# One PSUM ring of seven banks, an instruction order for each engine, and low keys made by GpSimd

## The edit

Three things change together. The scores lose their own banks: seven banks form one ring for scores and all else, a score chunk takes two neighbouring places and so does a pair of products for the maxima (M now counts pairs, `m` the takings by VectorE). PE, ScalarE, VectorE and GpSimd each get an order of their own. And ScalarE copies the whole keys with their bias from PSUM to SBUF (`kf`), which frees the bank; it then writes the rounded high part from that copy (`kh`), and GpSimd subtracts the high part from the copy (`kl`). To make room in SBUF some small tiles of the feed-forward part now lie inside the weight tiles that are done with, and F multiplies with the full 128 rows of a zeroed tile.

```diff
-TAKEN_BY_DVE = "kFMRQZWDBOHUY"
+TAKEN_BY_DVE = "FRQZWDBOHUY"
+TAKEN_BY_ACT = "TVXG"
+WIDTH = {"S": 2, "s": 2, "M": 2}
+NBANK = 7
-EVEN = order("""
-    own s0 T0 T1 D0 f0 M0 M1 M2 M3 S1 V0 O0 S2 T2 M4 M5 M6 M7 S3 rows S4 K0 k0 M8 M9 M10 M11 S5 V1 bias0
-    P0 S6 sum some F0 M12 M13 M14 M15 S7 V2 S8 K1 k1 rows1 M16 M17 M18 M19 S9 P1 bias1 S10 M20 M21 M22 M23
-    S11 neg K2 k2 R0 bias2 P2
-""")
+PE_EVEN = order("""
+    T0 T1 V0 M0 s0 f0 M1 S1 S2 M2 S3 M3 S4 S5 M4 S6 S7 M5 M6 P0 D0 K0 M7 S8 S9 M8 S10 M9 O0 S11 M10 M11 T2 K1 F0
+    V1 V2 K2 R0 P1 P2
+""")
+ACT_EVEN = order("""
+    T0 T1 V0 e0 e1 e2 e3 e4 e5 e6 e7 e8 e9 e10 e11 e12 e13 e14 e15 sum0 kf0 e16 e17 e18 e19 e20 e21 e22 kh0 e23
+    T2 kf1 kh1 kf2 V1 V2 kh2
+""")
+DVE_EVEN = order("""
+    own0 m0 m1 m2 m3 m4 m5 m6 m7 m8 m9 bias0 m10 m11 m12 m13 D0 m14 m15 m16 m17 m18 m19 O0 some0 bias1 m20 m21
+    m22 m23 F0 neg0 rows0 R0 rows1 bias2
+""")
+POOL_EVEN = order("""
+    kl0 q0 kl1 kl2
+""")
+PE_ODD = order("""
+    V0 T0 H0 s0 M0 f0 S1 S2 M1 S3 S4 M2 M3 G0 P0 M4 S5 M5 S6 S7 M6 S8 S9 M7 S10 S11 M8 M9 P1 P2 M10 M11 K0 U0 V1
+    T1 Y0 T2 D0 K1 F0 K2 R0 V2
+""")
+ACT_ODD = order("""
+    sum0 V0 T0 e0 e1 e2 e3 e4 e5 e6 e7 e8 e9 G0 e10 e11 e12 e13 e14 e15 e16 e17 e18 e19 e20 e21 e22 e23 kf0 kh0
+    T1 V1 T2 kf1 kh1 kf2 V2 kh2
+""")
+DVE_ODD = order("""
+    H0 own0 m0 m1 m2 m3 m4 m5 m6 m7 m8 m9 m10 m11 hid0 m12 m13 bias0 m14 m15 hid1 m16 some0 hid2 hid3 m17 bias1
+    m18 m19 m20 m21 U0 m22 m23 neg0 Y0 bias2 D0 R0 F0
+""")
...
-        left_bank = {"T": ctx_t_ready, "K": k_lo_ready, "F": q_flag_ready, "V": vals_ready,
+        left_bank = {"T": ctx_t_ready, "K": k_full_ready, "S": exp_done, "F": q_flag_ready, "V": vals_ready,
...
+            def low_keys(bt, n):
+
+                b, k, p = bt
+                at = slice(n * SEG, (n + 1) * SEG)
+                pool.wait_ge(k_hi_ready, NSEG * b + n + 1)
+                pool.tensor_tensor(k_lo[:, p, at], k_full[:, (p + n) % 2, :], k_hi[:, p, at].bitcast(F32), ALU.subtract)\
+                    .then_inc(k_lo_ready, 1)
...
+            def full_keys(slot, how, st):
+
+                n = slot[1]
+                b, k, p = later(st, AHEAD["kf"])
+                wait_bank_full(act, ("K", n, 0), how, st)
+                wait(act, k_lo_ready, NSEG * b + n - 1)
+                act.activation(k_full[:, (p + n) % 2, :], ps_p[:, BANK[how]["K", n, 0], 0:SEG], ACT.Identity,
+                               bias=bk_sb[:, 0:1]).then_inc(k_full_ready, 1)
+
+            def high_keys(slot, st):
+
+                n = slot[1]
+                b, k, p = later(st, AHEAD["kh"])
+                at = slice(n * SEG, (n + 1) * SEG)
+                act.wait_ge(k_full_ready, NSEG * b + n + 1)
+                wait(act, scores_ready, NC * (b - 2) + NG * (n + 1))
+                act.activation(k_hi[:, p, at], k_full[:, (p + n) % 2, :], ACT.Copy).then_inc(k_hi_ready, 1)
...
+            def maxima(slot, how, st):
...
+                for h in range(2):
+                    wait_bank_free(pe, ("M", n, h), how, st)
+                for h in range(2):
+                    rows = slice(SLOT * h, SLOT * (h + 1))
+                    pe.matmul(ps_p[0:MROWS, BANK[how]["M", n, h], 0:SEG],
+                              qry_hi[rows, p, 2 * r:2 * r + 2, :].rearrange("p a q -> p (a q)")[:, 0:MROWS],
+                              k_hi[rows, p, s * SEG:(s + 1) * SEG], start=True, stop=True)\
+                        .then_inc(bank_full[BANK[how]["M", n, h]], 1)
...
-            def open_score(bt, c):
+            def open_score(bt, c, how):
...
-                wait(pe, exp_done, 2 * (NC * b + c) - 1)
-                score(bt, c, 0, 3)
+                for h in range(2):
+                    wait_bank_free(pe, ("S", c, h), how, bt)
+                score(bt, c, how, 0, 3)
```

More of the change, by code:

```diff
@@ L42 @@
 AHEAD = {"T": 2, "K": 2, "F": 2, "V": 1, "M": 1, "R": 1, "D": -1,
-         "k": 2, "sum": 2, "some": 2, "bias": 2, "neg": 1, "own": -1}
+         "kf": 2, "kh": 2, "kl": 2, "sum": 2, "some": 2, "bias": 2, "q": 2, "m": 1, "neg": 1, "own": -1}
 OF_PAIR = "OHGUY"
 BANKED = "TKFVMRDOHGUYXQZWB"
-TAKEN_BY_DVE = "kFMRQZWDBOHUY"
-COUNT = {"T": 3, "K": 3, "F": 1, "V": 3, "M": NM, "R": 1, "D": 1}
+TAKEN_BY_DVE = "FRQZWDBOHUY"
+TAKEN_BY_ACT = "TVXG"
+COUNT = {"T": 3, "K": 3, "F": 1, "V": 3, "R": 1, "D": 1}
+WIDTH = {"S": 2, "s": 2, "M": 2}
+NBANK = 7
+NG = 4
+NP = NC
 def order(text):
@@ L56, in order @@
     return tokens
-EVEN = order("""
-    own s0 T0 T1 D0 f0 M0 M1 M2 M3 S1 V0 O0 S2 T2 M4 M5 M6 M7 S3 rows S4 K0 k0 M8 M9 M10 M11 S5 V1 bias0
-    P0 S6 sum some F0 M12 M13 M14 M15 S7 V2 S8 K1 k1 rows1 M16 M17 M18 M19 S9 P1 bias1 S10 M20 M21 M22 M23
-    S11 neg K2 k2 R0 bias2 P2
-""")
[L66 to L69, removed]
+PE_EVEN = order("""
+    T0 T1 V0 M0 s0 f0 M1 S1 S2 M2 S3 M3 S4 S5 M4 S6 S7 M5 M6 P0 D0 K0 M7 S8 S9 M8 S10 M9 O0 S11 M10 M11 T2 K1 F0
+    V1 V2 K2 R0 P1 P2
+""")
+ACT_EVEN = order("""
[21 more added lines that the diff above has]
+""")
+POOL_ODD = order("""
+    kl0 q0 kl1 kl2
 """)
@@ L86, in ahead_only, with passes @@
     return [slot for slot in base if AHEAD.get(slot[0], 0) in ahead]
[L89 to L102, removed]
+def passes(open_, lead, even, odd, tail, more_even, more_odd):
+    return {"open": order(open_), "lead": order(lead), "first_even": with_more(even, more_even, ahead=(0, 1, 2)),
+            "first_odd": with_more(odd, more_odd), "even": even, "odd": odd,
+            "last_even": ahead_only(even, (-1, 0, 1)), "last_odd": ahead_only(odd, (-1, 0)), "tail": order(tail)}
@@ new lines @@
+PE_PASS = passes(
+    "T0 T1 T2 X0 Q0 K0 K1 K2 F0",
+    "M0 M1 M2 T0 M3 T1 M4 T2 M5 K0 M6 K1 M7 K2 M8 V0 M9 V1 M10 F0 M11 V2 R0",
+    PE_EVEN, PE_ODD, "D0 O0 H0 G0 U0 Y0",
+    {"M2": "X1", "M4": "Q1", "M5": "B0", "M6": "X2", "M8": "Q2", "M9": "Z0"},
+    {"M3": "W0", "M4": "W1", "M5": "X3", "M7": "Q3"})
+ACT_PASS = passes(
+    "T0 T1 T2 X0 kf0 kh0 kf1 kh1 kf2 kh2 sum",
+    "T0 T1 T2 sum kf0 kh0 kf1 kh1 kf2 kh2 V0 V1 V2",
+    ACT_EVEN, ACT_ODD, "G0", {"e15": "abs X2", "e5": "X1"}, {"e11": "X3"})
@@ new lines @@
+DVE_PASS = passes(
+    "Q0 some F0 bias0 bias1 bias2",
+    " ".join(f"m{n}" for n in range(16)) + " some " + " ".join(f"m{n}" for n in range(16, 21))
+    + " F0 m21 m22 m23 neg R0 bias0 bias1 bias2",
+    DVE_EVEN, DVE_ODD, "own D0 O0 rows0 rows1 H0 hid0 hid1 hid2 hid3 U0 Y0",
+    {"m1": "norm1", "m7": "norm2", "m9": "Q1", "m11": "B0", "m17": "Q2", "m19": "Z0", "m21": "norm3"},
+    {"m7": "W0", "m9": "W1", "m15": "Q3"})
+POOL_PASS = passes("kl0 q0 kl1 kl2", "kl0 q0 kl1 kl2", POOL_EVEN, POOL_ODD, "", {}, {"%s%d" % POOL_ODD[0]: "fold"})
@@ L103, with bank_slots @@
 PREVIOUS = {"lead": "open", "first_even": "lead", "first_odd": "first_even", "even": "odd", "odd": "even",
             "last_even": "odd", "last_odd": "last_even", "tail": "last_odd"}
[L105 to L109, removed]
+def bank_slots(slots):
+    return [("S" if kind == "s" else kind, n, part) for kind, n in slots
+            if kind in BANKED or kind in WIDTH for part in range(WIDTH.get(kind, 1))]
+FLAT = {how: bank_slots(PE_PASS[how]) for how in PE_PASS}
@@ L116, in banks, with signalled @@
     return bank
-BANK = {how: banks(FLAT[how]) for how in PASS}
-def uses(how, bank):
-    return sum(b == bank for b in BANK[how].values())
+BANK = {how: banks(FLAT[how]) for how in FLAT}
+def signalled(how, bank):
+    return [s for s in FLAT[how] if BANK[how][s] == bank and s[0] != "S"]
 def fills_before(how, i, bank):
-    first = sum(uses(h, bank) for h in ("open", "lead", "first_even", "first_odd"))
-    body = uses("even", bank) + uses("odd", bank)
+    first = sum(len(signalled(h, bank)) for h in ("open", "lead", "first_even", "first_odd"))
+    body = len(signalled("even", bank)) + len(signalled("odd", bank))
     if how in ("even", "odd"):
-        return first + (i - 1) * body + (uses("even", bank) if how == "odd" else 0)
+        return first + (i - 1) * body + (len(signalled("even", bank)) if how == "odd" else 0)
     order = ["open", "lead", "first_even", "first_odd", None, "last_even", "last_odd", "tail"]
-    return sum((B // 2 - 2) * body if h is None else uses(h, bank) for h in order[:order.index(how)])
+    return sum((B // 2 - 2) * body if h is None else len(signalled(h, bank)) for h in order[:order.index(how)])
 def before(how, slot):
@@ L195, in xattn_ffn @@
         ctx_t = sb("ctx_t", [D, 2, SK])
+        k_full = sb("k_full", [D, 2, SEG])
         k_hi = sb("k_hi", [D, 2, SK], F32R)
@@ L217, in xattn_ffn @@
         attn = sb("attn", [128, 2, 2, SQ])
-        row_n = sb("row_n", [PAIR, 1, D])
-        row_scaled = sb("row_scaled", [PAIR, D])
-        row_q = sb("row_q", [PAIR, D], BF16)
+        row_n = w1_sb[0:PAIR, 0:1, :]
+        row_scaled = w1_sb[0:PAIR, 1, :]
+        row_q = w1_sb[0:PAIR, 2, :].bitcast(BF16)[:, 0:D]
         row_stat = sb("row_stat", [PAIR, 16])
@@ L225, in xattn_ffn @@
         hid_scaled = wtern[0:PAIR, 1, :]
```

(130 more changed lines are left out.)

31 lines of the change are left out of this document (6 added, 25 removed).

## The computation

```python
def xattn(query, key, value, mask, Wq, bq, Wk, bk, Wv, bv, Wo, bo):   # query: layernorm(x); key = value: ctx
    q, k, v = split_heads(query, Wq, bq), split_heads(key, Wk, bk), split_heads(value, Wv, bv)
    scores = jnp.einsum('bhqd,bhkd->bhqk', q, k) / jnp.sqrt(8.0)
    scores = jnp.where(mask == 0, -1e9, scores)            # mask [32, 1, 56, 1500]
    probs = jax.nn.softmax(scores, axis=-1)
    out = jnp.einsum('bhqk,bhkd->bhqd', probs, v)          # heads joined again: [32, 56, 128]
    return out @ Wo + bo
x = x + xattn(layernorm(x), ctx, ctx, mask, ...)           # ctx [32, 1500, 128]
x = x + bitlinear(gelu(bitlinear(layernorm(x), w1)), w2)   # bitlinear: both operands rounded
```

## Where the time went without the edit

| what | value |
|---|---|
| median of three runs | 1424.34 us |
| the profiled execution: time, span | 1425.48 us, 1423.7 us |
| TensorE (PE) busy, share of the span | 1134.3 us, 80% |
| VectorE (DVE) busy | 801.5 us, 56% |
| ScalarE (ACT) busy | 646.3 us, 45% |
| GpSimd (POOL) busy | 111.2 us, 8% |
| mean granted clock of TensorE | 0.911 |
| chain that ended last, by engine | PE 56%, DVE 19%, ACT 13%, issue 10% |

### One profiled run, no edit

The page is one execution under the profiler, slowest core; times in us unless marked ns, Lnnn a source line. Parts: engine busy times, 40 slices in busy tenths (PEclk is TensorE's granted clock), DMA queues, the critical chain, the costliest instruction groups (busy, mean ns, idle before and its releaser), DMA issues.

```text
span 1423.7 us, 32699 instructions
## 1 busy us (share of the span) xinstructions
PE 1134.3 (80%) x11716; PEld 780.0 (55%) x11716; DVE 801.5 (56%) x2689; ACT 646.3 (45%) x1176; POOL 111.2 (8%) x156
## 2 busy tenths in 40 slices
PE   5777888878788887888878788887888878788875
PEld 3455555555555655555555555655555555555553
DVE  5755556545565564556546466564556546466552
ACT  2244454444544444444444444444444444444452
POOL 4001000000000000000000000000000000000000
PEclk8798999989899898999989899998999989899997
DMA  6201111101111011111101111011111101110000
GB/s 140 74 3 41 42 43 43 32 10 41 41 42 41 20 27 37 42 41 42 35 8 40 41 42 41 22 25 35 42 41 42 37 5 40 41 42 0 2 2 4
DMA packets 59374, 49.34 MB, mean 35 GB/s; under 512 B 2784, under 2 KB 55632, under 8 KB 59344
## 3 DMA queue, kind: packets, MB, share of 16 engines
q1 hardware_dynamic: 57551, 48.11, 12.8%
q10 hardware_dynamic: 1793, 0.83, 0.2%
HBM read 47.91 MB, written 0.92 MB: 34 GB/s over the span
## 4 chain that ended last, share of the span: by engine, by line
PE 56%; DVE 19%; ACT 13%; issue 10%; DMA 1%; DVEq 1%; ACTq 0%; SPq 0%
PE ps_s L722 20%; PE ps_v L757 10%; PE ps_p L661 10%; PE ps_p L669 7%; DVE max_junk L930 6%; ACT probs L572 4%; ACT mask_sum_junk L536 3%; PE ps_p L657 3%; PE ps_p L654 3%; DVE k_lo L915 2%; ACT k_hi L558 2%; DVE recip L965 2%; ACT L572 1%; ACT L555 1%; DMA ctx_sb<-in_ctx_dram 1%
## 5 line engine op out<-in xcount | busy, mean ns | idle before, releaser
L572 ACT ACTIVATE probs<-ps_s 125x448 f32<-125x448 f32 x768 | 375.9, 541 | 553.5 <-PE ps_s L722 553.3
L930 DVE CUSTOM_DVE_ANT_0 max_junk<-ps_p,mask_bias 120x500 bf16<-120x500 f32 x768 | 474.2, 674 | 74.3 <-PE ps_p L669 65.5
L669 PE MATMUL ps_p<-k_hi,qry_hi 64*120 64x500 f32 x768 | 231.4, 469 | 110.8 <-DVE k_lo L915 90.1
L722 PE MATMUL ps_s<-qry_hi,k_hi 64*125 64x448 f32 x768 | 215.9, 472 | 22.7 <-ACT probs L572 22.6
L669 PEld LDWEIGHTS ps_p<-k_hi,qry_hi 64*120 64x120 f32 x768 | 97.6, 183 | 245.7 <-DVE k_lo L915 113.9
L915 DVE SCALAR_TENSOR_TENSOR k_lo<-ps_p,bk_sb,k_hi 128x500 fp32r<-128x500 f32 x96 | 70.8, 738 | 199.0 <-ACT k_hi L558 196.7
L757 PE MATMUL ps_v<-probs,vals 125*32 125x112 f32 x6144 | 177.4, 270 | 1.2 <-ACT probs L572 1.2
L722 PE MATMUL ps_s<-own_query,mask_bias 57*125 57x448 f32 x768 | 175.2, 387 | 0.8 <-DMA own_query<-shift 0.8
L722 PE MATMUL ps_s<-qry_hi,k_lo 64*125 64x448 f32 x768 | 174.8, 388 | 0.0
L722 PE MATMUL ps_s<-qry_lo,k_hi 64*125 64x448 f32 x768 | 173.0, 383 | 0.0
L757 PEld LDWEIGHTS ps_v<-probs,vals 125*32 125x32 f32 x6144 | 154.1, 115 | 17.4 <-issue 10.4
(11 more groups left out here) (122 smaller groups left out, 863.9 us busy)
## 6 DMA issues: line engine op xcount, KB each, us to landing
ctx_sb<-in_ctx_dram SPq DMA_DIRECT2D x31, 750.0 KB
mask_sb<-in_mask_Bx1xSxS_ik_dram SPq DMA_DIRECT2D x64, 328.1 KB
own_query<-shift SPq DMA_DIRECT2D x64, 1.8 KB
out_dram<-x_rows SPq DMA_DIRECT2D x16, 56.0 KB, 1.6
ctx_sb<-in_ctx_dram ACTq DMA_DIRECT2D x1, 750.0 KB
x_rows<-in_x_dram SPq DMA_DIRECT2D x1, 672.0 KB, 10.6
w_sb<-in_L_ffn_w_dram SPq DMA_DIRECT2D x2, 256.0 KB, 8.7
x_rows<-in_x_dram SPq DMA_DIRECT2D x1, 224.0 KB, 5.2
```

The lines of the kernel that those rows point to most:

```text
L572: act.activation(probs[:, c % NP, h], ps_s[0:KC, j % NS, 0:HC], ACT.Exp).then_inc(exp_done, 1)
L669: mm = pe.matmul(bank[0:MROWS, 0:SEG], qry_hi[rows, p, a:a + 2, :].rearrange("p a q -> p (a q)")[:, 0:MROWS], k_hi[rows, p, s * SEG:(s + 1 ...
L722: mm = pe.matmul(ps_s[0:KC, (2 * c + h) % NS, 0:HC].rearrange("k (a q) -> k a q", a=HH), key[part, :], query[part], start=(n == 0), stop=( ...
L930: dve.tensor_tensor_reduce(max_junk[0:MROWS, BANK[how][slot], :], bank[0:MROWS, 0:SEG], mask_bias[0:MROWS, p, s * SEG:(s + 1) * SEG].bitca ...
```

## Timing with the edit

Change in run time: -29.2%.

The changed kernel takes 1010.0 us (median of 4 runs, 1004.39 to 1013.62) against 1426.99 us of the kernel before on the same chip: a ratio of 0.7076, 95% interval 0.7035 to 0.7117. The profiled execution has a span of 1007.8 us.

A forecast was written before the change was run, and what follows sets the result against it. TensorE sets the pace: 32.5 us busy plus 2 us of waits make 34.5 instead of 42.5 us a batch, 248 us less over 31 batches, start and end unchanged: 1175 us, range 1090 to 1260.

The forecast's parts named there:

- The waits go: TensorE, steady part: waits of 3.6 us (maxima products) and 3.0 us (mask flag) a batch vanish; 2 us of waits remain.
- The clock comes back: TensorE, steady part: without the waits, 34.75 us busy a batch at mean clock 0.92 would be 32.0 at full clock.
- The step that failed: TensorE, steady part: 32.5 us busy a batch after the change, from 34.75 before.
- The sum: TensorE's batch: 32.5 us busy plus 2 us of remaining waits, 34.5 instead of 42.5 us; 248 us less over 31 batches.
- start and end: Parts of the kernel outside the steady batches: forecast to stay as they were.
- The other engines have room: Per batch: ScalarE 20 + 2.2 us, VectorE from 24 to 22, GpSimd from 2.9 to 6.7.
- VectorE's saving: VectorE gives up 3 x 0.74 us a batch, from 24 to 22 us.
- The strongest rival, a ring that holds up the scores: Single ring, freed in order: scores wait behind maxima too, 8 us a batch back; 1445 us with slower GpSimd keys; slower 0.04.
- The case against: How it would be slower: scores wait behind maxima (0.67 us each) in 12 rounds, 8 us a batch; 1445 us, chance 0.04.

## Looking back

### Why the forecast fell short

**The main cause.** TensorE now runs almost without a break: a batch takes 29.0 us, 27.5 busy and 1.5 idle, instead of 42.7, 34.9 busy and 7.8 idle, with the same products. This came in four steps, each measured on top of the one ahead: the mask sum one place earlier in the common list took the kernel from 1424.7 to 1284.4 us (140); keys copied whole out of PSUM, with the low part by GpSimd, to 1230.8 (54); one ring of seven banks for scores and all else, still in a common order, to 1185.5 (45); an order for each engine, to 1010.0 (175), which is the whole change. The last is the largest, but it needs the shared ring: with the same orders and the banks split three and four the kernel took 1351.2 us. Orders and ring together are worth 221 us; the ring is worth 45 under a common order and 341 under the orders of its own.

**The waits go: right.** The forecast said that the waits before the mask-flag product (48.5 us in sixteen batches) and the maxima products (57.4) vanish and some 2 us a batch remain. They fell to nothing and 2.3 us, and 1.5 us a batch of idle time remains, from 7.8.

**The clock comes back: right.** The forecast expected TensorE's 34.75 busy us a batch to become 32.0 at full clock and took 32.5. With the mask sum moved and nothing else, the granted clock of the steady part rose from 0.92 to 0.98 and the busy time fell to 524.49 / 16 = 32.8 us a batch. One 3.03 us wait was followed by a stretch with a mean granted clock of 0.75, in part at the 1.2 GHz level; the same place without the wait stayed at 2.4 GHz.

**The step that failed: busy time was taken for work.** The sum took TensorE's busy time, cleared of the slow clock, as work that stays: 32.5 us a batch. It is 27.5 after. Of the 5.5 us a batch between the forecast (34.5) and the time measured (29.0), 5.0 are this term: 155 us of the 165 missed. The waits came out 0.5 us a batch lower too, 15 us, and start and end, which were to stay, some 5 us longer. Products that overlap count once as busy time, so the same products take less of it close together: a pair of maxima products takes 0.39 us and four in a row 0.63, but three and a late fourth had taken 0.70 and 0.48. With the ring of seven in place of split banks, under a common order, the maxima products' busy time fell from 109.7 to 73.0 us in sixteen batches, and TensorE's from 32.7 to 31.2 us a batch. The separate orders then cut it from 31.2 to 27.5 at the same clock of 0.97: by line, the scores from 210.0 to 193.3 us in sixteen batches, V from 63.5 to 51.7, P from 86.7 to 80.2. Lines overlap, so these don't add up to the 60 us, and no run separates what the orders do. One part can be counted: TensorE changed 352 times in sixteen batches between products on 64 rows (scores, maxima) and larger ones under the common order, and 96 times after. Pairs of products beside a change start 0.31 us apart in the trace (709.01 to 709.32 us of the run with the common order), others 0.20. By that the 256 changes saved are worth some 26 us, an estimate.

The Trainium skill says, in Perfetto Trace Analysis, section Identifying the Most-Contended Engine, that matmul busy time is a poor measure of the distance to the limit since matmuls are pipelined, and that the busy share of weight loads is a better one. This case agrees: matmuls were busy 80% of the span before, which seems to leave a factor of 1.25, and the kernel became faster by 1.41; weight loads were busy 55% before and 71% after.

**The other engines have room: right, but for VectorE's saving.** GpSimd's low keys took 1.258 us against 1.27 estimated. ScalarE is busy 21.0 us a batch against 22 forecast. VectorE was to fall from 24 to 22 us and is at 23.8: it gave up the low keys, 2.2 us, but its small operations on row statistics became longer by 1.8 us (below).

**The strongest rival, a ring that holds up the scores, came only in part, and not with these orders.** The case against spoke of scores that wait behind maxima in one ring, 8 us a batch and 1445 us. In the changed kernel TensorE waits for exponentials and maxima for less than 1 us in sixteen batches. With the same ring under a common order it does wait: scores 16.8 us for exponentials and 7.1 for maxima, maxima products 13.5 for exponentials, against 8.8 in all with separate banks. That is 1.8 us a batch more, and the ring was 45 us faster even so. Under the separate orders it was split banks that made scores and exponentials wait for each other, 69.3 us in fourteen batches.

### What to carry to other kernels

When one engine's idle time is removed, count what its busy time is made of too: compare a group's length back to back with its length alone in the same trace. The former is a better guess for the time after; this was not tried ahead of a change here. Orders and buffers are one decision: an order that runs ahead pays only if the buffers let it, and under the same orders a shared ring of six (1068 us) did better here than seven banks in two groups (1351 us). And look first for the one letter that stands in the wrong place: a third of the gain was a mask sum that ScalarE did one place too late (140 of 417 us).

### What the runs showed of the hardware

GpSimd's work made some of VectorE's operations on single columns longer, though they share no tensor. The timeline of the kernel after, GpSimd and VectorE (start, length, idle before):

```profile
561.07 1.14 POOL L566 TENSOR_TENSOR qry_hi<-head_of_row,q_hi 128x448 fp32r<-128x448 f32 x1 [0.17 <-POOL q_lo L564]
561.25 0.97 DVE L913 TENSOR_TENSOR row_stat<-row_stat 112x1 f32<-112x1 f32 x1
562.26 0.16 DVE L914 SCALAR_TENSOR_TENSOR row_stat<-row_stat 112x1 f32<-112x1 f32 x1
562.28 1.14 POOL L567 TENSOR_TENSOR qry_lo<-head_of_row,q_lo 128x448 fp32r<-128x448 f32 x1
562.45 1.00 DVE L916 SCALAR_TENSOR_TENSOR row_stat<-row_stat 112x1 f32<-112x1 f32 x1
563.48 0.16 DVE L913 TENSOR_TENSOR row_stat<-row_stat 112x1 f32<-112x1 f32 x1
563.59 2.45 POOL L574 TENSOR_TENSOR k_lo<-k_full,k_hi 128x500 fp32r<-128x500 f32 x2 [0.16 <-POOL qry_lo L567]
563.67 1.18 DVE L914 SCALAR_TENSOR_TENSOR row_stat<-row_stat 112x1 f32<-112x1 f32 x1
564.89 1.16 DVE L916 SCALAR_TENSOR_TENSOR row_stat<-row_stat 112x1 f32<-112x1 f32 x1
...
566.86 0.27 DVE L1021 TENSOR_SCALAR shift<-ps_p 8x120 fp32r<-8x120 f32 x1 [0.23 <-DVE row_stat L916]
...
567.19 1.14 PE L749 MATMUL ps_p<-wv_sb,ctx_t 128*125 128x128 f32 x8 [2.39 <-DVE shift L1021]
```

The operations that read two SBUF tensors (L913, L914, L916) take 0.16 us alone and end with the GpSimd operation if one began ahead of them, at 0.97 to 1.18 us; those with one input keep their 0.15 us throughout, as at 560.69 us, beside a GpSimd operation from 560.60 to 560.90. In sixteen batches 32 of these 72 operations began while GpSimd ran, and all 32 took 0.96 to 1.19 us; the other 40 took 0.16. Half of the 32 stand beside the new low keys (L574), half beside the spreading of the queries (L566, L567), which GpSimd did before as well: what is new there is that the two meet. In the kernel before, where the chain of row statistics ran while GpSimd stood idle, all of them took 0.16 us.

In this pair of batches four were stretched, by 3.7 us in all; the shift behind them came late, and TensorE waited 2.39 us. Over eight pairs that is the 19.2 us of its wait for the shift, most of the idle time that is left. That it would vanish without the stretching is likely, as 3.7 us are more than 2.39, but no run moves these operations. The wait costs more than its length, for the granted clock is low behind it (columns: bounds, length, busy of TensorE, its weight loads, VectorE, ScalarE, GpSimd, clock, DMA):

```profile
567.20:575.00 7.80, 7.51 (x56) 6.81 (x58) 5.09 (x19) 4.33 (x9) 0.00 (x0) 0.78 0.21 64
```

The Trainium skill, SBUF — State Buffer, section Who interferes with whom, says that a VectorE instruction with two SBUF inputs contends with a GpSimd instruction that reads SBUF, that one with at most one SBUF input does not, outside certain modes, and that the order of issue decides who blocks. The rows above agree.
